# Self-attention of a four-layer kernel: all batches run as one stream of step slots

## What was changed

All batches of a stage become one stream of 64 slots, one to a step, written out without a hardware loop. A slot of TensorE holds: the scores of two steps ahead, one pair of key heads of the next batch (bank 7), in even slots the head outputs of the quad before and in odd slots one quarter of the next batch's values (both bank 6), then this step's transposes. The output product of a batch is split into two halves of four head pairs, in its slot 5 and in slot 1 of the next batch; each half is added to the residual. Values get two buffers, probabilities three, and their sums and reciprocals three. All key and value copies in the slots are VectorE's; the copy of the normalised input by GpSimd falls away. Keys and values of the first batch are made ahead of the stream. The buffers and the four rules that place work in slots:

```diff
+PROBS = 3
...
             B["xn"] = a.take(BATCH * TOKENS).rearrange("p (b t) -> p b t", t=TOKENS)
-            B["xb"] = a.take(TOKENS)
             B["kx"] = a.take(HEADS * TOKENS).rearrange("p (h t) -> p h t", t=TOKENS)
-            B["v"] = a.take(2 * 1024).rearrange("p (j c) -> p j c", j=2)
-            B["p"] = a.take(2 * 1024).rearrange("p (s h t) -> p s h t", s=2, t=TOKENS)
+            B["v"] = a.take(2 * 2 * 1024).rearrange("p (s j c) -> p s j c", s=2, j=2)
+            B["p"] = a.take(PROBS * 1024).rearrange("p (s h t) -> p s h t", s=PROBS, t=TOKENS)
             B["pt"] = a.take(4 * 1024).rearrange("p (s h j t) -> p s h j t", s=2, h=4, j=2)
             B["ot"] = a.take(PAIRS * TOKENS).rearrange("p (g t) -> p g t", t=TOKENS)
             B["max"] = a.take(8).rearrange("p (s h) -> p s h", s=2)
-            B["sum"] = a.take(8).rearrange("p (s h) -> p s h", s=2)
-            B["rinv"] = a.take(8).rearrange("p (s h) -> p s h", s=2)
+            B["sum"] = a.take(4 * PROBS).rearrange("p (s h) -> p s h", s=PROBS)
+            B["rinv"] = a.take(4 * PROBS).rearrange("p (s h) -> p s h", s=PROBS)
             return B
...
-        MISC, SPARE = 6, 3
-
-        def self_loop(eng, body):
-
-            with eng.Fori(0, BATCH - 1) as b:
-                body(b, True)
-            body(BATCH - 1, False)
+        def key_of(s, b, st):
+
+            k = (st - 2) % STEPS
+            nb = b + (1 if st >= 2 else 0)
+            return (nb, k) if nb < s["seqs"] + BATCH else None
+
+        def value_of(s, b, st):
+
+            nb = b + 1
+            return (nb, st // 2) if st % 2 == 1 and nb < s["seqs"] + BATCH else None
+
+        def output_of(s, b, st):
+
+            if st % 2 == 1 or (st == 0 and b == s["seqs"]):
+                return None
+            return (b, st // 2 - 1) if st else (b - 1, QUADS - 1)
+
+        def wo_of(s, b, st):
+
+            if st == 5:
+                return (b, 0)
+            return (b - 1, 1) if st == 1 and b > s["seqs"] else None
+
+        def self_slots(s, slot):
+            for b in range(s["seqs"], s["seqs"] + BATCH):
+                for st in range(STEPS):
+                    slot(b, st)
...
```

TensorE, the order of a batch before:

```diff
-                pe.wait_ge(s["xb"], nb + 1)
-                value(0, misc(0))
-                value(1, spare(0))
-                pe.wait_ge(s["kq0"], nb + 1)
-                scores(0)
-                pe.wait_ge(s["kq1"], nb + 1)
-                scores(1)
-                value(2, misc(1))
-                value(3, spare(1))
-                keys_late(4, misc(2))
-                keys_late(5, spare(2))
-                for st in range(STEPS):
-                    if st == 2:
-                        pe.wait_ge(s["spare_free"], nb * SPARE + 4)
-                    if st == 4:
-                        pe.wait_ge(s["misc_free"], nb * MISC + 6)
-                    if st + 2 < STEPS:
-                        scores(st + 2)
-                    if st in (1, 2):
-                        keys_late(5 + st, misc(2 + st))
-                    if follow and st == STEPS - 2:
-                        first_keys(b + 1, 0)
-                    transposes(st)
-                    if st % 2 == 0 and st:
-                        head_outputs(st // 2 - 1)
-                head_outputs(QUADS - 1)
-                if follow:
-                    first_keys(b + 1, 1)
-                pe.wait_ge(s["ot"], nb * QUADS + (QUADS + 1))
-                where, full = misc(5)
-                for g in range(PAIRS):
-                    mm = nc.tensor.matmul(where[:, 0:TOKENS], wo1[:, g, :], ot[:, g, :], start=(g == 0), stop=(g == PAIRS - 1))
-                mm.then_inc(full, 1)
-
...
```

TensorE, after:

```diff
+            def scores(T):
+                nb, st = divmod(T, STEPS)
+                q, t = divmod(st, 2)
+                pe.wait_ge(s["key_free"], nb * STEPS + 2 * q + 2)
+                if T >= first * STEPS + 2:
+                    pe.wait_ge(s["exp"], T - 1)
+                for i in range(2):
...
+            def transposes(T):
+                pe.wait_ge(s["scaled"], T + 1)
+                for f, (full, freed) in enumerate(((s["pt_full0"], s["pt_free0"]), (s["pt_full1"], s["pt_free1"]))):
+                    if T > first * STEPS:
+                        pe.wait_ge(freed, T)
...
+            def head_outputs(nb, q):
+                pe.wait_ge(s["pt_free0"], nb * STEPS + 2 * q + 2)
+                pe.wait_ge(s["pt_free1"], nb * STEPS + 2 * q + 2)
+                pe.wait_ge(s["value_free"], min(nb * QUADS + 4 + (q + 1 if q < QUADS - 1 else 4), (first + BATCH) * 4))
+                if nb * QUADS + q > first * QUADS:
+                    pe.wait_ge(s["ot"], nb * QUADS + q)
...
+            def project(nb, part):
+                pe.wait_ge(s["ot"], nb * QUADS + 2 * part + 2)
+                for g in range(4 * part, 4 * part + 4):
+                    mm = nc.tensor.matmul(ps[:, 7, 0:TOKENS], wo1[:, g, :], ot[:, g, :], start=(g == 4 * part), stop=(g == 4 * part + 3))
+                mm.then_inc(s["wo"], 1)
+
+            def slot(b, st):
+                T = b * STEPS + st
+                if T + 2 < steps:
+                    scores(T + 2)
+                use = key_of(s, b, st)
+                if use is not None:
+                    pe.wait_ge(s["key_free"], use[0] * STEPS + use[1])
+                    done = 2 * b + (1 if st > 5 else 0) - (1 if st < 2 else 0)
+                    if done > 2 * first:
+                        pe.wait_ge(s["res"], done)
+                    key(*use, 7)
+                use = output_of(s, b, st)
+                if use is not None:
+                    head_outputs(*use)
+                use = value_of(s, b, st)
+                if use is not None:
+                    done = b * QUADS + (st - 1) // 2
+                    if done > first * QUADS:
+                        pe.wait_ge(s["ot"], done)
+                    value(*use, 6)
+                transposes(T)
+                use = wo_of(s, b, st)
+                if use is not None:
+                    pe.wait_ge(s["key_free"], min(b * STEPS + st + 7, steps))
+                    project(*use)
+
+            for k in range(4):
+                key(first, k, 4 + k)
+            scores(first * STEPS)
+            for k in range(4, 6):
+                key(first, k, k - 2)
+            for i in range(4):
+                if i != 1:
+                    pe.wait_ge(s["key_free"], first * STEPS + min(i + 1, 4))
+                value(first, i, 4 + i)
+            pe.wait_ge(s["key_free"], first * STEPS + 6)
+            scores(first * STEPS + 1)
+            pe.wait_ge(s["value_free"], first * QUADS + 4)
+            self_slots(s, slot)
+            head_outputs(first + BATCH - 1, QUADS - 1)
+            pe.wait_ge(s["res"], (first + BATCH) * 2 - 1)
+            project(first + BATCH - 1, 1)
...
```

ScalarE, after:

```diff
+            def slot(b, st):
+                T = b * STEPS + st
+                if T + 2 < steps:
+                    exps(T + 2)
+                turn(T)
...
```

VectorE, after:

```diff
+            def residual(nb, part):
+                dve.wait_ge(s["wo"], nb * 2 + part + 1)
+                x = tokens(nb - first)
+                if part == 0:
+                    nc.vector.scalar_tensor_tensor(x, ps[:, 7, 0:TOKENS], vec(bias), x, ALU.add, ALU.add).then_inc(s["res"], 1)
+                else:
+                    dve.wait_ge(s["res"], nb * 2 + 1)
+                    nc.vector.tensor_tensor(x, ps[:, 7, 0:TOKENS], x, ALU.add).then_inc(s["res"], 1)
+
+            def slot(b, st):
+                T = b * STEPS + st
+                if T + 2 < steps:
+                    maxima(T + 2)
+                use = key_of(s, b, st)
+                if use is not None:
+                    key(*use, 7)
+                if T + 1 < steps:
+                    inverse(T + 1)
+                use = output_of(s, b, st)
+                if use is not None:
+                    outputs(*use)
+                use = value_of(s, b, st)
+                if use is not None:
+                    value(*use)
+                turn(T)
+                use = wo_of(s, b, st)
+                if use is not None:
+                    residual(*use)
+
+            for k in range(4):
+                key(first, k, 4 + k)
+            maxima(first * STEPS)
+            for k in range(4, 6):
+                key(first, k, k - 2)
+            maxima(first * STEPS + 1)
+            inverse(first * STEPS)
+            self_slots(s, slot)
+            outputs(first + BATCH - 1, QUADS - 1)
+            residual(first + BATCH - 1, 1)
...
```

GpSimd, before and after:

```diff
-            xn, xb, p = B["xn"], B["xb"], B["p"]
-            pool.wait_ge(*lnp["ready"])
-            with pool.Fori(0, BATCH) as b:
-                nb = b + s["seqs"]
-                nc.gpsimd.tensor_copy(xb, xn[:, bass.ds(b, 1), :].rearrange("p a t -> p (a t)")).then_inc(s["xb"], 1)
-                for st in range(STEPS):
-                    t = st % 2
-                    pool.wait_ge(s["rinv"], nb * STEPS + (st + 1))
```

(222 more changed lines are left out.)

## The computation

```python
x = x + attention(layer_norm(x, g1, b1), layer_norm(x, g1, b1), wq1, wk1, wv1, wo1, bo1)
...
q, k, v = x @ wq, ctx @ wk, ctx @ wv                      # 16 heads of 64
sim = einsum('bhid,bhjd->bhij', q, k) * 64 ** -0.5
attn = softmax(sim, axis=-1)
out = einsum('bhij,bhjd->bhid', attn, v)                  # heads joined: 1024 wide
return out @ wo + bo
```

## The kernel as it stood

| what | before |
|---|---|
| time, median of 3 (us) | 2612.18 |
| time of the profiled execution (us) | 2609.43 |
| its span (us) | 2607.6 |
| mean granted TensorE clock, of full speed | 0.964 |
| busy: TensorE / VectorE / ScalarE / GpSimd | 85% / 73% / 54% / 55% |
| row maxima, L473, VectorE, 128 x 1024: one takes | 1220 ns |
| copies out of PSUM, L244, VectorE, 128 x 512 (mean over its forms) | 710 ns |
| exponential, L417, ScalarE, 128 x 256 (four to a step) | 477 ns |
| scaling, L531, GpSimd, 128 x 1024 | 1893 ns |

### Profiler output for the unedited kernel

One profiled execution on the slowest core, in us unless ns is written; L12 is line 12 of the kernel. 1 busy time (PEld: TensorE's weight loads), 2 busy tenths in 40 slices (PEclk: granted clock), 3 DMA queues, 4 the chain that ended last, 5 costly groups with the idle time before them and its releaser, 6 DMA issues.

```text
span 2607.6 us, 37850 instructions
## 1 busy us (share of the span) xinstructions
PE 2213.8 (85%) x13356; PEld 1167.9 (45%) x13356; DVE 1912.3 (73%) x2203; ACT 1395.9 (54%) x3002; POOL 1424.7 (55%) x726
## 2 busy tenths in 40 slices
PE   8888888889878888888888888888886889888888
PEld 5566554564423333333333333333332556555456
DVE  4454546746639999999999999999997445454674
ACT  4454543353355666666666766666662545454334
POOL 3243331302347888888888888988885224233130
PEclk8999999999978999999999999999997899999999
DMA  3000001001000000000000000000000000000000
GB/s 118 0 0 0 0 2 73 0 5 71 0 11 1 1 1 6 8 6 1 1 6 13 1 1 1 7 3 1 1 1 1 1 0 0 0 0 1 1 0 16
DMA packets 9356, 23.53 MB, mean 9 GB/s; under 512 B 1360, under 2 KB 5808, under 8 KB 8208
## 3 DMA queue, kind: packets, MB, share of 16 engines
q1 hardware_dynamic: 9232, 21.87, 2.4%
HBM read 20.82 MB, written 1.05 MB: 8 GB/s over the span
## 4 chain that ended last, share of the span: by engine, by line
issue 33%; PE 29%; DVE 24%; POOL 10%; ACT 3%; POOLq 0%; DMA 0%; DVEq 0%; ACTq 0%
DVE ps L1171 11%; POOL arena L531 8%; DVE arena L1176 7%; PE ps L962 4%; PE ps L894 4%; PE ps L611 3%; PE ps L585 3%; PE ps L594 2%; PE ps L573 2%; PE ps L997 2%; PE ps L602 1%; PE ps L736 1%; PE ps L739 1%; PE ps L744 1%; PE ps L180 1%
## 5 line engine op out<-in xcount | busy, mean ns | idle before, releaser
L1240 POOL TENSOR_TENSOR arena<-arena 128x1280 f32<-128x1280 f32 x256 | 757.2, 2960 | 186.4 <-DVE arena L1176 185.4
L1176 DVE TENSOR_TENSOR_SCAN arena<-arena,ps 128x640 f32<-128x640 f32 x512 | 761.3, 1487 | 17.7
L962 PE MATMUL ps<-arena,rep 32*128 32x320 f32 x2048 | 427.0, 493 | 183.2 <-DVE arena L1176 174.2
L1109 ACT ACTIVATE arena<-ps 128x638 f32<-128x638 f32 x512 | 358.5, 700 | 393.1 <-PE ps L954 386.3
L241 ACT ACTIVATE arena<-ps 128x512 f32<-128x512 f32 (+3 forms) x488 | 267.8, 561 | 509.9 <-PE ps L594 151.2
L531 POOL TENSOR_TENSOR arena<-arena 128x1024 f32<-128x1024 f32 x128 | 242.2, 1893 | 479.0 <-DVE arena L479 479.0
L954 PE MATMUL ps<-arena,rate 32*128 32x320 f32 x2048 | 427.7, 495 | 4.2 <-POOL arena L1222 4.2
L1171 DVE TENSOR_TENSOR ps<-ps,arena 128x640 f32<-128x640 f32 x512 | 416.2, 813 | 6.7 <-PE ps L962 6.6
L244 DVE COPY arena<-ps 128x512 f32<-128x512 f32 (+1 forms) x344 | 242.6, 710 | 212.3 <-PE ps L292 84.5
L962 PEld LDWEIGHTS ps<-arena,rep 32*128 32x128 f32 x2048 | 158.8, 188 | 455.1 <-DVE arena L1176 364.5
L417 ACT ACTIVATE arena<-ps,arena 128x256 f32<-128x256 f32 x512 | 235.1, 477 | 73.8 <-DVE arena L473 73.8
(11 more groups left out here) (145 smaller groups left out, 3236.1 us busy)
## 6 DMA issues: line engine op xcount, KB each, us to landing
bq<-in_bq SPq DMA_DIRECT2D x5, 1024.0 KB, 5.8
bo<-in_bo SPq DMA_DIRECT2D x3, 1024.0 KB, 8.0
m<-in_mtaps SPq DMA_DIRECT2D x4, 512.0 KB, 4.4
resid<-in_x SPq DMA_DIRECT2D x4, 256.0 KB, 4.0
wk<-in_wk SPq DMA_DIRECT2D x2, 512.0 KB, 4.9
wv<-in_wv SPq DMA_DIRECT2D x2, 512.0 KB, 7.5
wo<-in_wo SPq DMA_DIRECT2D x2, 512.0 KB, 8.9
wf<-in_wf SPq DMA_DIRECT2D x2, 512.0 KB, 8.9
```

Of the source, the lines that this page charges most:

```text
L962: mm = nc.tensor.matmul(ps_u(n, k), rep[rows, q * 8:q * 8 + 8, :].rearrange("p e n -> p (e n)"), B["u"][rows, p, i, :], start=True, stop=True)
L1109: nc.scalar.activation(B["da"][:, n % DEEP, :, 1:SEQ], ps_dt_pair[:, :, 1:SEQ], ACT.Exp).then_inc(s["da"], 1)
L1176: nc.vector.tensor_tensor_scan(whole(B["h"], n % HDEEP), whole(B["da"], n % DEEP), ps_dbu(n), 0.0, ALU.mult, ALU.add).then_inc(s["h"], 1)
L1240: nc.gpsimd.tensor_tensor(both, both, B["csb"][:, p:p + 1, :].to_broadcast([P, 4, SEQ]), ALU.mult).then_inc(s["hc"], 2)
```

## A guess before measuring

TensorE's 38.9 us per batch was taken as near the bound. Eight batches at 38.9 instead of 44.64 give 46 us per stage, minus 10 and about 3: 33, twice 66, so 2546 us, range 2520 to 2588.

## On the chip

Change in run time: -2.8%.

| | before | after |
|---|---|---|
| median (us), lowest to highest | 2612.72 (2603.77 to 2616.36), 4 runs | 2540.34 (2538.56 to 2542.75), 4 runs |
| ratio | 1 | 0.9723, 95% interval 0.9706 to 0.974 |
| span of the profiled execution (us) | 2607.6 | 2536.8 |
| first keys to last residual of L0's self-attention (us) | 363.81 | 325.06 |
| from there to the end of Mamba's final normalisation (us, code not changed) | 1634.48 | 1640.53 |

The kernel became 72.4 us faster, by 2.8%. In the profiled executions L0's self-attention gave 38.75 us and the last stretch 38.05; the stretch between, which the change does not touch, was 6.05 us longer.

The account below looks back on a forecast made before the run.

Parts of the forecast that it names:

- Bound and sum: Self-attention: TensorE's own work, summed from start to start, is 38.9 us per batch; other engines fit in a 4.9 us slot.
- Where TensorE waited before: Self-attention's batch boundary: work falls back into a chain, GpSimd idles 16.28 us, and 5.7 us per batch are waiting.
- Filling and draining: Ends of each self-attention stage: first batch's keys and values and last batch's steps hide behind nothing, 10 us off the gain.
- Small waits: Handovers in each self-attention stage: about 3 us taken off the gain.
- The way to the other side: Single banks 6 and 7: TensorE waits for one VectorE copy in 128 slots, 102 us back, about 2640 us; slower 0.06.

## Afterwards

### Why the prediction was right

The main cause: TensorE does the same 39 us of products per batch as before, and it no longer waits in mid-stream. A batch went from 44.64 to 38.99 us, and the profile after shows 38.99 us of TensorE busy in those 38.99, with no gap between groups.

- *Bound and sum.* I added TensorE's groups from start to start to 38.9 us per batch and took that as the new pace. Measured: 38.99. The other engines fitted in, as I had said: VectorE is busy for 26.46 us of a batch, and running every GpSimd scaling twice left the pace at 38.99.
- *Where TensorE waited before.* I had put the 5.7 us of waiting in a batch down to the boundary, where GpSimd sat idle for 16.28 us behind a chain through product, residual, values, scores and softmax. The size was about right (44.64 us with TensorE busy in 39.43), but the picture was so only in part: the profile's list of TensorE's waits in one batch before (who waited for whom: total us, times, longest) has no wait for a whole chain:

```profile
PE ps L292 <- ACT arena L241: 1.3, 1, 1.3
PE ps L344 <- DVE arena L244: 1.3, 2, 0.8
PE ps L355 <- ACT arena L241: 0.9, 1, 0.9
PE ps L292 <- DVE arena L244: 0.7, 2, 0.4
PE ps L317 <- DVE resid L516: 0.7, 1, 0.7
PE ps L344 <- POOL arena L531: 0.5, 1, 0.5
```

  Only the last line, 0.5 us, is a wait for a scaling (L531); the rest are waits for copies out of PSUM (L241, L244) and for the residual addition (L516); the longest, 1.3 us, is a key pair behind ScalarE's copy of values, which stood behind eight exponentials. By the timeline 3.8 us lie around the boundary and 1.3 us (transposes behind VectorE's copies) in mid-batch, and in GpSimd's 16.28 us TensorE waited no more than 1.9: keys, product and values filled the rest. What the change took away was therefore mainly short handovers between TensorE and the copies, not one long uncovered chain.
- *What took the waits away.* Both halves of the change are needed. With the next batch's keys and values spread, but its scores held back until the batch before was finished, the kernel took 2629.78 us, slower than before, with 4.8 us of waits per batch and a lower clock besides. With the scores crossing the boundary, but keys and values in one block (and ScalarE copying transposes out before the next exponentials), it took 2579.03 us, or 33.7 us less than its own runs of before; with the same order on ScalarE and the work spread, 2538.03 us, another 41.0. The softmax chain of a step needs work beside it in every slot: the crossing provides it at the boundary, and the spread keys and values provide it in between.
- *Filling and draining.* I took 10 us off each stage for it. Eight batches at 38.99 instead of 44.64 would give 45.2 us; L0's stage gave 38.75, so the term was 6.5 us. It would have been about 8 without the 1.6 us that one batch of the kernel before lost to a lower clock (46.22 us).
- *Small waits.* I took off another 3 us per stage for handovers. There were none in mid-stream. These two terms are why I said 2546 and the time was 2540.34: I expected 66 us, the two stretches with self-attention gave 38.75 + 38.05 = 76.8, and 6.05 were lost again in code that the change does not touch. So the nearness to 2546 is in part luck: by the two stretches alone the time would have been about 2535.
- *The way to the other side* that I named, TensorE waiting in each slot for VectorE's copies out of the two single banks, did not happen: TensorE has no wait at all between the second and the last batch of L0.
- *What I left out.* The hardware loop was 0.45 us of what a batch lost: the kernel before with its loops written out had batches of 44.19 us and took 2599.87 us, of which gain about half lay in unchanged code.

Still open: why the unchanged stretch from L0's self-attention to the end of Mamba took 1628.52 us with the loops written out, 1634.48 before and 1640.53 after. The traces go as far as the clock: in that order its 8604 matmuls are busy for 1361.92, 1368.02 and 1375.78 us, and TensorE is at the lower clock for 119, 137 and 157 us. Why it is so more often in one kernel than in another no run shows. Nor does any run take back alone the third buffer for probabilities, the second for values, the split of the output product, or the move of copies from ScalarE to VectorE.

### What to carry to other kernels

Sum the bounding engine's work per iteration from start to start; if the iteration takes longer, the difference is what a better order can give at most, and here it gave nearly all of it (5.65 of 5.74 us a batch). Read the bounding engine's own waits before naming a cause: the longest idle time here was GpSimd's, 16.28 us, and most of it cost nothing. Work that does not depend on the chain belongs beside the chain everywhere, the boundary between iterations included: moving it from one place to another only moves the wait, as the run with spread keys but a drained boundary shows (2629.78 us). An order that is free when slots are full (ScalarE's copy behind four exponentials, 2540 against 2538 us) can cost much when they are light (2630.63 against 2579.03 us, or 44.46 against 41.93 us a batch).

### What the hardware showed

TensorE's clock fell after short waits, and then products took nearly twice as long. At the start of the stream after, TensorE waits 4.26 us and the next scores take 2.08 us instead of 1.13; the timeline of TensorE and the granted clock of the stretch from those scores on:

```profile
42.97 2.08 PE L332 MATMUL ps<-arena 64*128 64x256 f32 x8 [4.26 <-ACT arena L242]
44.98 1.76 PE L315 MATMUL ps<-arena,m 128*128 128x256 f32 x4
46.58 1.04 PE L343 MATMUL ps<-ident,arena 128*128 128x128 f32 x8
```

```profile
42.97:46.40 3.43, 3.43 (x12) 2.40 (x13) 1.23 (x1) 0.04 (x1) 0.00 (x0) 0.52 0.00 0
46.40:50.00 3.60, 3.60 (x23) 2.65 (x22) 2.62 (x5) 2.39 (x10) 1.89 (x1) 1.00 0.00 0
```

A granted clock of 0.52 is close to the lower of the two levels, 1.2 of 2.4 GHz. The Trainium skill, page "TensorE: Matmul & The Clock Gate", section "What's actually happening", says that the throttled state is the default and that activity releases it; the two rows agree, 0.52 after the wait and 1.00 further on. The kernel before met the same in one batch of each stage: in L0 one took 129.92 - 83.70 = 46.22 us instead of 44.64, and in it a stretch of 3.09 us was granted 0.52, after waits of no more than 1.32 us in one piece (first TensorE's row at the last of them, then the stretch):

```profile
85.77 1.59 PE L292 MATMUL ps<-arena,m 128*128 x4 [1.32 <-ACT arena L241]
```

```profile
86.20:89.29 3.09, 3.09 (x12) 1.59 (x11) 0.78 (x2) 0.00 (x0) 1.04 (x1) 0.52 0.00 0
```

An order without waits therefore also removes this loss in mid-stream, where the batches of L0 after show it nowhere: all of them between the second and the last take 38.98 or 38.99 us.
